# When GpSimd's bias additions run, and where the scaling and three rests of turned h stand

**Profiler page.** How to read it: one execution, slowest core, us unless ns; L and a number is a source line. 1 busy time by engine, 2 the same in 40 slices (tenths; PEclk the granted TensorE clock), 3 DMA queues, 4 the chain that set the end, 5 groups by cost and what they waited for, 6 DMA issues and landing times.

```text
span 789.8 us, 12282 instructions
## 1 busy us (share of the span) xinstructions
PE 770.3 (98%) x3617; PEld 637.0 (81%) x3617; DVE 613.0 (78%) x1558; ACT 476.8 (60%) x993; POOL 212.9 (27%) x265
## 2 busy tenths in 40 slices
PE   9999999999999999999999999999999999999995
PEld 8888888878788787878878787887878788787874
DVE  4846788797878879687887968778797887879666
ACT  4775674747567474756747475674747567474352
POOL 0000140513314051331504133150413315042533
PEclk9999999999999999999999999999999999999998
DMA  8225055370635537064453606455260644526002
GB/s 293 54 48 154 27 120 161 76 199 10 183 92 119 160 67 206 6 173 105 115 164 61 190 28 173 106 116 163 55 198 26 166 113 110 169 50 208 23 0 109
DMA packets 97539, 90.74 MB, mean 115 GB/s; under 512 B 6128, under 2 KB 69872, under 8 KB 97520
## 3 DMA queue, kind: packets, MB, share of 16 engines
q1 hardware_dynamic: 97232, 89.97, 42.3%
q10 hardware_dynamic: 288, 0.52, 0.2%
HBM read 57.93 MB, written 32.54 MB: 115 GB/s over the span
## 4 chain that ended last, share of the span: by engine, by line
PE 54%; DVE 21%; ACT 18%; issue 5%; POOL 1%; DVEq 0%; POOLq 0%
PE ring L304 17%; PE ring L376 11%; PE gram L304 7%; PE ring L378 5%; ACT x_in L613 4%; PE gram L376 4%; PE gram L378 4%; DVE kernels L941 3%; ACT q_sb L649 3%; DVE v_lo L815 3%; DVE x_in L846 3%; ACT v_hi L585 2%; DVE c_degc_g L945 2%; DVE turns L840 2%; PE gram L336 2%
## 5 line engine op out<-in xcount | busy, mean ns | idle before, releaser
L304 PE MATMUL gram<-turns 128*128 128x512 f32 x512 | 164.4, 392 | 0.0
L585 ACT ACTIVATE turns<-ring 128x512 fp32r<-128x512 f32 x102 | 60.9, 598 | 121.5 <-PE ring L378 113.5
L304 PEld LDWEIGHTS gram<-turns 128*128 128x128 f32 x512 | 96.2, 188 | 19.4
L304 PE MATMUL ring<-w_vo_hi,turns 128*128 128x512 f32 x256 | 101.3, 396 | 0.0
L304 PE MATMUL ring<-w_vo_half,turns 128*128 128x512 f32 x256 | 99.8, 390 | 0.0
L304 PE MATMUL ring<-w_vo_lo,turns 128*128 128x512 f32 x256 | 99.7, 390 | 0.0
L304 PE MATMUL gram<-y_low,turns 128*128 128x512 f32 x256 | 99.7, 390 | 0.0
L1228 POOL TENSOR_SCALAR c_less_mean<-c_sum_x 128x4 f32<-128x4 f32 x15 | 3.6, 240 | 349.0 <-ACT x_in L622 326.2
L1241 POOL TENSOR_TENSOR x<-x,bias_b 128x512 f32<-128x512 f32 x60 | 80.7, 1375 | 4.0 <-DVE c_fac_l L909 4.0
L815 DVE TENSOR_TENSOR y_low<-ring,turns 128x512 fp32r<-128x512 f32 x102 | 69.0, 683 | 14.2 <-ACT turns L585 14.2
L815 DVE TENSOR_TENSOR v_lo<-ring,v_hi 128x512 fp32r<-128x512 f32 x64 | 43.9, 687 | 30.5 <-ACT v_hi L585 30.5
(11 more groups left out here) (216 smaller groups left out, 1804.4 us busy)
## 6 DMA issues: line engine op xcount, KB each, us to landing
x_in<-in_x SPq DMA_DIRECT2D x68, 256.0 KB, 4.6
spilled<-x_in SPq DMA_DIRECT2D x60, 256.0 KB, 4.6
turns<-spilled SPq DMA_DIRECT2D x60, 256.0 KB, 4.3
x<-in_x SPq DMA_DIRECT2D x60, 256.0 KB, 5.6
out<-x SPq DMA_DIRECT2D x58, 256.0 KB, 2.1
squares<-row_of SPq DMA_DIRECT2D x15, 256.0 KB, 3.1
kernels<-in_w_lang_t SPq DMA_DIRECT2D x2, 512.0 KB, 4.3
x<-in_w_grav_t SPq DMA_DIRECT2D x2, 512.0 KB, 6.7
```

The source lines that it names most:

```text
L304: mm = pe.matmul(dst, lhs(a, t), rhs(b, t), start=(t == 0 and (a, b) == passes[0]), stop=(t == terms - 1 and (a, b) == passes[-1]))
L585: act.activation(dst, src, ACT.Copy).then_inc(S[done], 1)
```

**Old kernel.**

| | before |
|---|---|
| time, median of 3 runs | 792.1 us (791.41 to 792.39) |
| profiled execution / its span | 791.72 us / 789.8 us |
| TensorE busy | 770.3 us (98%) |
| VectorE busy | 613.0 us (78%) |
| ScalarE busy | 476.8 us (60%) |
| GpSimd busy | 212.9 us (27%) |
| bias addition, GpSimd L1241, mean of 60 | 1375 ns |
| sum over exponentials, VectorE L941, min / median / max of 64 | 382 / 420 / 1509 ns |
| scaling by the factor, ScalarE L677, waiting for the factor | 34.3 us, 16 times |
| one pair, Y's stage: second product of kind G starts; the L rest that frees its bank starts, lasts | 313.07; 310.96, 0.68 us |
| same pair: idle of VectorE before the first rest of the turned kernel | 1.39 us |

**Task.**

```python
h = jnp.maximum(_layernorm(x), 0.0)
# K_l: masked relu of cosine similarities of h W_lang^T, rows divided by their sums
# K_g: masked exp(-d2 / (2 sigma^2)) of squared distances of h W_grav^T, rows divided by their sums
K = w_l * K_l + (1.0 - w_l) * K_g
x = x + (K @ (h @ W_V.T)) @ W_O.T
h = jnp.maximum(_layernorm(x), 0.0)
x = x + einsum('bnf,nm->bmf', h, adj * adj) + bias
```

**Change tried.** Three edits. GpSimd waits, ahead of the bias additions of pair q, until the row sums of both batches' exponentials of pair p = q + 1 are done. ScalarE scales the first batch's exponentials in the next pair's Y stage instead of after the second block of V. VectorE makes three of the four rests of turned h (it was two) in the next pair's Y stage, and one (it was two) between the third and fourth rest of V.

```diff
 # ScalarE
             def kernel_and_y(p, par):
                 q = p - 1
-                split_y(p, par, L, (0, 1))
+                split_y(p, par, L, (0,))
+                scale_g(q, 0)
+                split_y(p, par, L, (1,))
                 scale_g(q, 1)
                 split_y(p, par, L, (2, 3))
...
                 split_hi(p, "mm_v", "v_lo", v[0], "v_hi", (1,))
-                scale_g(p, 0)
                 halve(p + 1, 1 - par, (0, 1))
 # VectorE
                 split_y(p, par, L, (0,))
-                twice_rest(p, par, (2, 3))
+                twice_rest(p, par, (1, 2, 3))
                 split_y(p, par, L, (1,))
...
                 split_lo(p, "v_hi", "v_lo", v, "v_lo", (2,))
-                twice_rest(p + 1, 1 - par, (0, 1))
+                twice_rest(p + 1, 1 - par, (0,))
                 split_lo(p, "v_hi", "v_lo", v, "v_lo", (3,))
 # GpSimd
                 inverse_norms(p)
                 if not first:
+
+                    after(pool, "kg_sum", C, p, C)
                     add_bias(q)
```

**Forecast.** TensorE, busy for 98% of the span, was taken to bound the kernel; removing 14 stalls of 0.86 us (12.0 us) from 792.1 gave 780.1, rounded up to 780.5 us for a small new wait, range 778.5 to 786.5.

**Outcome.** Faster: a run takes 1.6% less time than it did.

| | before | after |
|---|---|---|
| time, median | 792.15 us (791.41 to 792.39, 4 runs) | 779.31 us (778.93 to 779.76, 4 runs) |
| ratio, 95% interval | | 0.984 (0.9823 to 0.9857) |
| span of the profiled execution | 789.8 us | 778.0 us |
| mean granted clock of TensorE in it, share of full speed | 0.997 | 0.997 |
| start of one pair's Y to the next one's, TensorE | 306.03 to 352.26: 46.23 us | 301.70 to 347.05: 45.35 us |

The kernel is 12.84 us faster. A pair takes 0.88 us less on TensorE; over the 14 pairs of the loop that is 12.3 us.

A forecast was written before the change was run, and what follows sets the result against it.

The forecast's parts named there:

- The sum: Whole kernel: 14 pairs each losing 0.86 us on TensorE give 12.0 us, so 792.1 falls to 780.1 us.
- a small new wait: Allowance for the start of a new wait: the forecast time rounded up from 780.1 to 780.5 us.
- The fourth rest of V in time: Convolution's third product: the fourth rest of V should end near 303.1, before TensorE wants it at 303.32.
- The additions: GpSimd's four bias additions, moved behind the sums ending near 298.3, should last until about 304, in time for the last store.
- The way to a slower kernel: Held additions end after the convolution, making finishing sums and Y's rests late, some 0.3 us per pair: 796 us; slower 0.06.
- Y's stage: VectorE gets 0.64 us more there, absorbed: banks come free 1.43 us ahead of use, and it idles 1.39 us later.
- The step that failed: GpSimd's additions, moved behind the sums, would hold up at most the second batch's small operations on VectorE.
- A second step: The fourth rest of V came late for two reasons: stretched VectorE sums delaying ScalarE, and two rests of turned h, 1.28 us.
- the stretched sums: While GpSimd's bias additions ran, VectorE's sum over an exponential took 1.51 us instead of about 0.42; ScalarE sat 2.21 us.

**Why the prediction was right, and which steps of it were not.**

**The main cause.** TensorE lost 0.88 us in each of the loop's 14 pairs, because the third product of the convolution waited for the PSUM bank that VectorE frees with the fourth rest of V. The change takes this stall away: a pair falls from 46.23 to 45.35 us on TensorE, 14 x 0.88 = 12.3 us, and the time from 792.15 to 779.31. What takes it away is shorter lists ahead of that rest: with the scaling moved out of ScalarE's list and one rest of turned h out of VectorE's, and GpSimd's additions left where they were, the kernel took 779.23 us. GpSimd's wait for the sums, the first part that the change names, is not needed for it; alone it brought 1.9 us (789.61 against 791.5).

**The sum** was 14 stalls of 0.86 us, 12.0 us; measured were 12.84, with an interval of the ratio that stands for 11.3 to 14.0. The term was read from spacings of the matmuls, the wait and the slower restart behind it. From the list of waits alone it would have been 8.1 us. The 0.4 us that the forecast added for a small new wait had no counterpart: after the change no wait of TensorE comes back in every pair.

**The fourth rest of V in time** held: it was forecast to end about 0.2 us before TensorE wants it, and ended 0.32 us before, and ScalarE's rounding, which itself waits for TensorE, was the last thing ahead of it.

**The additions** were forecast to end near 304 and before the last store. They started when the sums were over and lasted 5.51 us, until 300.47, 1.5 us before VectorE's last addition of the convolution. Counted from the start of the convolution, 298.03 after and 301.48 before, that is 303.9 on the forecast's scale. The way to a slower kernel, additions that outlast the convolution, did not come about.

**Y's stage** held to the tenth: 0.82 us of room were left in front of the tightest bank where 0.8 was forecast, and VectorE's idle time fell from 1.39 to 1.12 us.

**The step that failed** is that the additions, moved behind the sums, would "hold up at most the second batch's small operations". They also held the rest of turned h that VectorE makes there, 1.26 us instead of 0.68. The forecast had no price for this, and that it cost nothing was luck: the held rest was over at 298.05, and ScalarE's rounding of V's fourth block came later still, at 298.83. With both rests left in place it is the main loss. GpSimd's wait alone, without the other two parts, kept 0.68 us of the stall in each pair, with the two rests at 2.97 us instead of 1.28. The wait and the moved scaling, without the moved rest, took 788.1 us, 5.1 us more than the moved scaling alone.

**A second step was too simple:** the stall was put down to the stretched sums and to the two rests, as if the change had to lift both. The stall has more than one sufficient cure. Alone, GpSimd's wait gained 1.9 us, the moved scaling 8.5 and the moved rest 8.2, 18.6 in all where the whole gains 12.84. The moved scaling and rest together reach the whole gain (779.23 us), GpSimd's wait and the moved rest too (779.74 us), the wait and the moved scaling do not (788.1 us). So no share of the 12.84 us belongs to one part; the moved rest is in both pairs that reach it, and each of the other two can stand for the other.

The profiled executions differ by 11.8 us in their spans: 12.3 us of the pairs, less 0.5 us by which the last pair, from the start of its Y to the end, was longer after (68.18 against 67.67 us). TensorE's last matmul ends 60.4 us into that stretch in both, and VectorE's last addition 1.3 us later, so the 0.5 us lies behind the computing, where the stores of the output are left; why they took longer stays open.

**What to carry to other kernels.**

Price a stall of TensorE by the spacing of the matmuls around it and not by the list of waits: here the list had 8.1 us of 12.3, and none of the 0.23 to 0.28 us a pair that were left with the scaling or the rest moved alone. The list counts from where the profile puts the end of the matmul ahead, 0.40 us after its start, but the next one would have started 0.23 us after it, so the first 0.17 us of each wait are not in it. Where several lists meet at one wait, shortening any of them may be worth most of the gain, and the gains do not add up: ScalarE's list alone gave 8.5 us of 12.84 here, VectorE's alone 8.2, and both together all of it. Work on GpSimd that is moved away from one operation of VectorE runs beside another: look at what VectorE will be doing in the new place, and which of it reads only SBUF. Here GpSimd's wait alone made the sums quick again and gained only 1.9 us, as two rests beside the additions now took 2.97 us instead of 1.28.

**What the runs showed of the hardware.**

An addition of two SBUF tiles on GpSimd (about 1.4 us) holds up some operations of VectorE and not others, in both of the places where it stood. The mean durations of VectorE's rows after (busy us, mean ns, idle us) show the two operations, of which one is held before and the other after:

```profile
L841 DVE SCALAR_TENSOR_TENSOR turns<-turns 128x512 fp32r<-128x512 f32 x60 | 46.5, 816 | 0.0
...
L942 DVE CUSTOM_DVE_ANT_0 kernels<-kernels,mask 128x256 f32<-128x256 f32 x64 | 23.9, 411 | 0.0
```

The restart of TensorE behind a stall costs the same 0.12 us behind a wait of 0.14 us (with one rest of turned h moved and nothing else) as behind one of 0.74 (before): the second matmul comes 0.35 us after the first instead of 0.23. The trace shows a weight load that waited too. Its row of before starts at 304.06, with the matmul that needs it, where the weight load of the matmul at 303.09 starts 0.23 us ahead, at 302.86:

```profile
304.06 0.19 PEld L304 LDWEIGHTS ring<-h1s_hi,adj_hi 128*128 128x128 f32 x1 [1.01 <-DVE v_lo L815]
```

The matmul at 304.06 takes 0.51 us instead of 0.39 to 0.40, which is the same 0.12 us. That the late weight load is the reason was not tested by a run.
